# Dealing eight stores of zeros over three blocks of a sort, and loading five weight pieces two stages earlier

**Profiler page.** How to read it: one execution, slowest core, us unless ns; L and a number is a source line. 1 busy time by engine, 2 the same in 40 slices (tenths; PEclk the granted TensorE clock), 3 DMA queues, 4 the chain that set the end, 5 groups by cost and what they waited for, 6 DMA issues and landing times. The chain is left out here.

```text
span 3107.1 us, 46816 instructions
## 1 busy us (share of the span) xinstructions
PE 2715.6 (87%) x13298; PEld 1435.3 (46%) x13298; DVE 2299.3 (74%) x5037; ACT 1471.3 (47%) x2391; POOL 875.5 (28%) x1066
## 2 busy tenths in 40 slices
PE   8527947614999999999999999999999999949997
PEld 7516622202444444445444444444544444425553
DVE  7836968857777777777777777777777777548886
ACT  4302633306555555555555555555555555312221
POOL 5500028700122222222222222222222222213333
PEclk6558967756999999999999999999999999969999
DMA  5696038820011111111111111111111111058774
GB/s 179 226 417 250 0 134 291 294 106 24 31 52 55 54 51 51 51 51 52 53 56 49 50 47 49 42 42 39 39 43 41 40 39 39 28 189 271 256 256 155
DMA packets 125675, 325.65 MB, mean 105 GB/s; under 512 B 24523, under 2 KB 24945, under 8 KB 124208
## 3 DMA queue, kind: packets, MB, share of 16 engines
q1 hardware_dynamic: 89712, 233.93, 21.4%
q0 software_dynamic: 35904, 91.03, 8.9%
HBM read 183.36 MB, written 164.01 MB: 112 GB/s over the span
## 5 line engine op out<-in xcount | busy, mean ns | idle before, releaser
L1192 PE MATMUL l_ps_out<-w_hi,l_f_lo 128*128 128x512 f16 x2844 | 1078.8, 379 | 0.0
L1192 PE MATMUL l_ps_out<-w_lo,l_f_hi 128*128 128x512 f16 x2844 | 1078.8, 379 | 0.0
L1192 PE MATMUL l_ps_out<-w_hi,l_f_hi 128*128 128x512 f16 x2844 | 1078.7, 379 | 0.0
L1243 ACT ACTIVATE weights<-l_ps_agg,g_mid 128x512 f32<-128x512 f32 x316 | 201.2, 695 | 614.3 <-PE l_ps_agg L1184 614.3
L1192 PEld LDWEIGHTS l_ps_out<-w_hi,l_f_lo 128*128 128x128 f16 x2844 | 278.4, 98 | 336.3 <-issue 1.1
L1192 PEld LDWEIGHTS l_ps_out<-w_lo,l_f_hi 128*128 128x128 f16 x2844 | 278.3, 98 | 310.6 <-issue 1.1
L1192 PEld LDWEIGHTS l_ps_out<-w_hi,l_f_hi 128*128 128x128 f16 x2844 | 278.5, 98 | 308.9 <-issue 1.1
L1151 POOL TENSOR_SCALAR l_ve<-l_mv 128x1 f32<-128x1 f32 x79 | 35.0, 444 | 1146.8 <-DVE l_mv L1420 1146.8
L1269 ACT CAST l_f_hi<-weights 128x1024 f16<-128x1024 f32 x158 | 166.8, 1056 | 210.5 <-DVE weights L1322 210.5
L1398 DVE SCALAR_TENSOR_TENSOR l_f_lo<-weights,l_f_hi 128x512 f16<-128x512 f32 x79 | 54.7, 692 | 203.6 <-ACT l_f_hi L1296 203.6
L1257 ACT ACTIVATE l_side<-l_ps_agg,g_mid 128x512 f16<-128x512 f32 x316 | 202.7, 708 | 0.0
(11 more groups left out here) (297 smaller groups left out, 4585.9 us busy)
## 6 DMA issues: line engine op xcount, KB each, us to landing
slot_dram<-s_cleared SPq DMA_DIRECT2D x8, 6144.0 KB, 43.8
x_both<-slot_dram SPq DMA_DIRECT2D x96, 512.0 KB, 4.0
part_dram<-e_part SPq DMA_DIRECT2D x98, 256.0 KB, 4.9
n_x<-in_x SPq DMA_DIRECT2D x80, 256.0 KB, 3.1
weights<-in_x SPq DMA_DIRECT2D x79, 256.0 KB, 2.6
out<-weights SPq DMA_DIRECT2D x79, 256.0 KB, 2.0
g_expert_w<-in_expert_w SPq DMA_DIRECT2D x16, 1024.0 KB, 7.7
weights<-in_spline_w SPq DMA_DIRECT2D x8, 1024.0 KB, 13.4
```

The source lines that it names most:

```text
L1192: mm = pe.matmul(ps_out[b][:, :], lhs[b][:, f, cols], rhs[:, ch, f, :], start=first and f == fs[0] and ch == 0 and part == 0, stop=last an ...
L1243: done = act.activation(y[g][:, j, :], flat(ps_agg[b]), ACT.Abs, bias=c.mid[:, 2 * g + j:2 * g + j + 1], scale=20.0)
```

**Timings so far.**

- median of three runs: 3103.84 us
- the profiled execution's own time, its span: 3108.86 us, 3107.1 us
- granted TensorE clock, mean: 0.912
- PE, DVE, ACT, POOL busy: 87%, 74%, 47%, 28%
- DMA, mean: 105 GB/s
- stores of zeros: x8, 6144.0 KB each, 43.8 us median from issue to landing
- spline weight pieces: x8, 1024.0 KB each, 13.4 us median

**Computes.**

```python
edge_index = jnp.stack([src, dst])                    # 12,500 edges, 10,000 nodes, 512 features
x = x + gnn(_layernorm(x), W, a, base_w, spline_w, edge_index)
x = x + ffn(_layernorm(x)[None], switch_w, switch_b, expert_w, expert_b)[0]

# gnn: attention over edges, a weighted sum per node, then a layer of B-splines
HW = h @ W
s, t = HW @ a[:512, 0], HW @ a[512:, 0]
e = leaky_relu(s[row] + t[col], 0.2)
ex = exp(e - segment_max(e, row)[row])
att = ex / segment_sum(ex, row)[row]
agg = segment_sum(att[:, None] * h[col], row)
out = silu(agg) @ base_w.T + einsum('nip,oip->no', b_splines(agg), spline_w)   # 8 splines each

# ffn: each token goes to the best of 16 experts; 750 seats in each, the rest pass through
buf = zeros((16, 750, 512)).at[routes, pos].set(xf)
y = einsum('ecd,efd->ecf', buf, expert_w) + expert_b[:, None, :]
out = where(keep[:, None], y[routes, min(pos, 749)], xf) * route_probs[:, None]
```

**Modification.** The eight stores of zeros, until now all issued in the first block of the sort, are issued one in the first block, five in the second and two in the third. The wait for them stays at the end of the third block. The loads of weight pieces 4 to 8 move from the end of the edge stage into the softmax stage, behind the load of the sorted rows.

```diff
+        def clear(sp, first, end):
+            for e in range(first, end, 2):
+                sp.dma_start(slot_dram.rearrange("(n p) d -> p n d", p=P)[:, e * ST:(e + 2) * ST, :],
+                             wide(cleared[:, :].unsqueeze(1), [P, 2 * ST, 2 * D])).then_inc(blank_stored, 16)
...
                 sp.dma_start(meta_dram.rearrange("(p a) k -> p (a k)", p=P), blank[:, :]).then_inc(blank_stored, 16)
-                for e in range(0, NEXP, 2):
-                    sp.dma_start(slot_dram.rearrange("(n p) d -> p n d", p=P)[:, e * ST:(e + 2) * ST, :],
-                                 wide(cleared[:, :].unsqueeze(1), [P, 2 * ST, 2 * D])).then_inc(blank_stored, 16)
+                clear(sp, 0, 2)
                 sp.wait_ge(row_bc, 16)
...
+            @block.sync
+            def _(sp):
+                clear(sp, 2, 12)
+
             @block.vector
...
             @block.sync
             def _(sp):
+                clear(sp, 12, NEXP)
                 sp.wait_ge(blank_stored, 16 * (1 + NEXP // 2))
...
-def softmax_phase(nc, m, c, row_dram):
+def softmax_phase(nc, m, c, row_dram, base_w, spline_w):
...
                 sp.dma_start(c.rowb[:, :, :].rearrange("p t e -> p (t e)"),
                              row_dram.rearrange("(o t) p -> o (t p)", o=1).broadcast_to([P, EP])).then_inc(landed, 16)
+                load_weights(sp, c, base_w, spline_w, range(EARLY, NPC))
                 sp.wait_ge(landed, 32)
...
             groups(sp, step)
 
-            load_weights(sp, c, base_w, spline_w, range(EARLY, NPC))
             for b in range(U):
                 sp.wait_ge(stored[b], 16 * G)
```

More of the change, by code:

```diff
@@ L1726, in build @@
                 c.rowb = ectx.enter_context(nc.sbuf_tensor("rowb", [P, ET, P], F32))
-                softmax_phase(nc, m, c, row_dram)
+                softmax_phase(nc, m, c, row_dram, base_w, spline_w)
                 edge_phase(nc, m, c, x, part_dram, base_w, spline_w)
```

**After the run.** The edit saved 2.7% of the run time.

The changed kernel takes 3019.04 us (median of four runs, 3015.66 to 3022.29) against 3103.4 us before (four runs, 3099.57 to 3105.6); the ratio is 0.9731, 95% interval 0.9716 to 0.9745. That is 84.4 us less. The profiled execution took 3015.66 us, its span is 3013.9 us, the mean granted TensorE clock 0.926 (0.912 before, where the 72.5 us without computing count at 0.50), and TensorE is busy for 90% of the span (87% before).

The account below looks back on a forecast made before the run. Where the change acts, the prediction took the kernel to be bound by the sync engine's issuing of stores, not by computing. Its terms, -72 - 8 + 5 = -75 us, gave 3028 us, range 3018 to 3040.

Parts of the forecast that it names:

- the held first block: First block of the sort: with one store left in it, the gap falls from about 72.5 us to 0.6, -72 us.
- The later blocks: Second and third block of the sort: issuing the seven moved stores, 14.6 us each, loses 0 to 5 us.
- the stated reason: Carry stage: without weight loads just ahead in the sync queue, the small load lands in 3 to 5 us, -8 us.
- the term for the first gathers of the edge stage: Start of the edge stage: the moved 5 MB of weight loads run into its first gathers, +2 to +8 us.
- The way to a time that was not faster: Sort: dealt-out stores hold each later block, 72 us return, gathers lose 6 more, 3108 us; within 0.2% 0.02, slower 0.02.

**Why the prediction was right, and where it was not.**

**The main cause is the held first block.** Before, the first block of the sort had nothing left to compute at 181.3 us, but the sync engine went on issuing stores of zeros until 253.3 us, and the next block began only when it was done: TensorE waited 74.45 us. With one store left in that block the wait was 2.22 us and the block 72.2 us shorter; 72 had been forecast. The granted clock of the 92 us of computing that follow was 0.96 before and 0.97 after, so the clock is not the cause. With the stores dealt out and the weight loads left where they were, the kernel took 3030.13 us against 3103.98: this part alone gives 73.9 of the 84.4 us.

**The later blocks hide the other seven stores.** The forecast allowed up to 5 us of loss there; the second and third block together got 0.7 us shorter. It took 14.6 us as what an issue costs and so expected five to need 73 us in the second block. That figure was a mean over issues of 8.7 to 22.2 us. The five needed 51.6 us (from 179.28 to 230.84): the first two took 4.3 us together and the next three 47.25, 15.8 each, as long as one store of 6 MB takes to move (an estimate: 6,144 KB at 400 GB/s, the rate with all eight in the second block, make 15.7 us). The reading that fits, though no run isolates it, is that the queue takes about two such stores at once and the next issue waits until one has moved: with all eight in the second block, too, the first two took 5.4 us together and the third 14.95. With all eight stores in the second block their issuing outlasted the block's computing by 8 us, VectorE waited 8.49 us, and the second and third block took 9.6 us longer (3028.38 us in all, one execution). So it is not the traffic that cost 72 us before: some 36.7 MB of zeros beside the second block left its computing as long as it was (92 us, with 400 instead of 119 GB/s moving).

**The carry stage gained 8.5 us, 8 were forecast, but not for the stated reason alone.** The prediction laid the wait to the small load's place behind 5 MB of weights in one queue. With the weight loads issued right behind that load instead of ahead of it, TensorE's wait for it fell from 10.5 to 1.91 us, yet the stage took 18.3 us instead of 20.4; without the weight loads it takes 11.95. A gather on GpSimd's queue, needed at the same place, took 7.5 us to land beside the weights and 3.3 without them. Of the 8.5 us, 2.1 are the order and 6.4 the traffic. The size came out all the same, because the change takes the loads out of the stage and so ends both; in part that is luck. TensorE used the small load 12.4 us after its issue before and 2.6 after, where 3 to 5 were forecast: 9.8 us sooner, of which the gather, now the last to land, left 8.5. The Trainium skill, in "DMA: Bandwidth & Descriptors", section "Issuing engines are not separate DMA queues", says that transfers started by the sync engine and by GpSimd run on the same 16 DMA engines and interleave. By that rule moving the loads behind the small one cannot free the gather; the 7.5 against 3.3 us agree.

**The step that failed is the term for the first gathers of the edge stage.** It was put at +2 to +8 us, 5 in the sum; measured is +0.2. The weight loads did delay the gathered rows there: VectorE's first statistics began 14.50 us after the stage's first store instead of 12.59. In the three traces without weight loads there, VectorE's wait for the gathers was 13.80 to 13.88 us, in the three with them 14.74 to 15.74. But the delay was free. GpSimd issues 14 gathers before it turns to the next step, which took it until 19.5 us after that store before, and VectorE had been waiting for GpSimd. The timelines of the kernel before and of the kernel after, all engines, show it:

```profile
453.89 4.25 DVE L813 BATCH_NORM_STATS2 e_stats<-e_got 128x6 f32<-128x512 f32 x7 [13.84 <-DMA e_got<-in_x,e_index]
...
460.81 0.29 POOL L795 TENSOR_SCALAR e_ve<-e_mv 128x7 f32<-128x7 f32 x1
...
462.74 3.28 DVE L829 TENSOR_SCALAR e_normal<-e_got,e_mv,e_rstd 128x512 f32<-128x512 f32 x7 [1.92 <-POOL e_rstd L797]
```

```profile
380.60 4.25 DVE L823 BATCH_NORM_STATS2 e_stats<-e_got 128x6 f32<-128x512 f32 x7 [15.74 <-DMA e_got<-in_x,e_index]
...
385.69 0.38 POOL L805 TENSOR_SCALAR e_ve<-e_mv 128x7 f32<-128x7 f32 x1 [0.22 <-issue]
...
387.70 3.28 DVE L839 TENSOR_SCALAR e_normal<-e_got,e_mv,e_rstd 128x512 f32<-128x512 f32 x7 [0.40 <-POOL e_rstd L807]
```

VectorE's wait for the gathers grew by 1.90 us (13.84 to 15.74), its next wait, for GpSimd, shrank by 1.52 (1.92 to 0.40). The slack was then used up: GpSimd's next step began 19.59 us after the store, 0.16 us after VectorE's result for it (385.53 us), and had itself been idle for 0.22. A longer delay would probably have cost time; no run here tried one.

**A gain of 1.5 us was not counted.** Issuing the five weight loads took 2.67 us at the end of the edge stage, between the last result stored and the block's end. From that last store to the carry stage it took 5.20 us before and 3.70 after; it was 3.70 in every trace without the loads there, to 0.04 us, and 5.27 with them put back.

The forecast of 3028 us and the measured 3019.04, 1 us above the lower end of the forecast range, differ by 9.0 us: 4.8 from the gathers, 1.5 from the edge stage's end, 0.5 from the carry stage, 0.9 from the sort; the 1.3 left are within the scatter of stages that the change does not touch. The way to a time that was not faster, every later block held as the first was, is what the run with all eight stores in the second block shows on a small scale; with five and two there was no such hold. Its price of 3108 us was added up wrong: with the 72 us back and 6 more lost in the gathers, 3028 becomes 3106.

**What to carry to other kernels.**

Where a block starts late though no engine computes, look at the queue of the engine that issues transfers: large stores that nothing in the block waits for can still hold its end if issuing them outlasts its computing, so give each block only as many as move within its computing time. When a bulk transfer is taken out of a short stage, count every transfer of that stage, on all queues, as one that it may have delayed, and look in the stage where it goes for an engine with slack of its own: there the same delay may be free, as far as the slack goes.

**What was not expected of the hardware.**

- Issuing a 6 MB store from the sync engine took 2.2 us each, on average, for the first two of the sort's second and third block and 15.8 us for the three behind them in the second. That the queue has room for about two such stores is the reading that fits; no run isolates it. From the sync engine's timeline of the kernel after, the two stores of the third block, issued 40 us after the last issue before them, and the last three of the second block, issued right behind two others (3 x 15.75):

```profile
271.41 4.35 SPq L357 DMA_DIRECT2D slot_dram<-s_cleared  x2
```

```profile
183.59 47.25 SPq L357 DMA_DIRECT2D slot_dram<-s_cleared  x3
```

- The Trainium skill, in "Perfetto Trace Analysis", section "DMA Instruction — HWDGE (DVE, Sync)", says that the profiled window of such an instruction takes in the generation of its descriptors and that the data movement is not in it. The rows agree for the 2.2 us, as these stores landed 36.1 us (median of the eight) after their issue. Behind two others the window is as long as a store takes to move (6 MB in 15.75 us), so a window can also hold time in which earlier stores move.
- With 400 GB/s of stores from SBUF beside it, the second block of the sort computed as fast as with 119 GB/s: the same 686 matmuls in the same 91.7 us.
